# Four-layer GNN stack: the copy and the remainder of a head's turned probabilities in one operation per engine instead of two

**Trace summary.** The page is one execution under the profiler, slowest core; times in us unless marked ns, Lnnn a source line. Parts: engine busy times, 40 slices in busy tenths (PEclk is TensorE's granted clock), DMA queues, the critical chain, the costliest instruction groups (busy, mean ns, idle before and its releaser), DMA issues.

```text
span 604.5 us, 9478 instructions
## 1 busy us (share of the span) xinstructions
PE 583.7 (97%) x3486; PEld 540.2 (89%) x3486; DVE 407.0 (67%) x758; ACT 271.3 (45%) x452; POOL 220.6 (36%) x253
## 2 busy tenths in 40 slices
PE   3999999999999999999999999999989999999996
PEld 2899999999999997778999999888779999888785
DVE  6999996676688668998878643433795333525455
ACT  4433225333354449997245545322364333424211
POOL 5957888875859925666001000000010000000013
PEclk9999999999999999999999999999999999999999
DMA  9996657679985793002546454534163334553002
GB/s 228 318 332 130 124 113 132 124 171 238 250 173 154 118 158 54 2 2 36 122 115 113 111 158 134 172 106 137 36 104 101 110 111 132 165 177 113 1 23 82
DMA packets 109228, 78.24 MB, mean 129 GB/s; under 512 B 46713, under 2 KB 101860, under 8 KB 109184
## 3 DMA queue, kind: packets, MB, share of 16 engines
q1 hardware_dynamic: 95872, 62.21, 38.4%
q0 software_dynamic: 13104, 15.42, 14.7%
q10 hardware_dynamic: 208, 0.03, 0.0%
HBM read 70.68 MB, written 6.96 MB: 128 GB/s over the span
## 4 chain that ended last, share of the span: by engine, by line
PE 83%; DVE 8%; ACT 5%; issue 2%; DMA 1%; SPq 0%; DVEq 0%; ACTq 0%
PE ps L1335 24%; PE ps L1337 24%; PE ps L1336 24%; PE ps L1428 3%; ACT b_hi L735 2%; DVE b_lo L1039 2%; PE ps L1614 1%; PE ps L1629 1%; DMA x_sb<-in_x_dram 1%; DVE stats L910 1%; PE ps L1379 1%; PE ps L1684 1%; DVE x_sb L1215 1%; ACT tmp L728 1%; DVE b_lo L1206 1%
## 5 line engine op out<-in xcount | busy, mean ns | idle before, releaser
L1335 PE MATMUL ps<-a_hi,ring_hi 128*128 128x384 f32 (+1 forms) x320 | 107.4, 336 | 0.5 <-DVE a_lo L953 0.5
L1337 PE MATMUL ps<-a_lo,ring_hi 128*128 128x384 f32 (+1 forms) x320 | 107.0, 334 | 0.0
L1336 PE MATMUL ps<-a_hi,ring_lo 128*128 128x384 f32 (+1 forms) x320 | 106.9, 334 | 0.0
L904 DVE TENSOR_TENSOR ring_lo<-raw,ring_hi 128x1024 fp32r<-128x1024 f32 (+2 forms) x56 | 67.2, 1219 | 54.6 <-ACT ring_hi L597 54.4
L597 ACT ACTIVATE ring_hi<-raw 128x1024 fp32r<-128x1024 f32 (+2 forms) x56 | 57.5, 1046 | 57.7 <-PE ps L1337 57.7
L490 POOL DMA_INDIRECT cells<-rows,place x48 | 74.4, 1550 | 21.3 <-issue 11.3
L897 DVE STREAM_TRANSPOSE ps<-raw 128x1024 f32<-128x1024 f32 x56 | 69.9, 1250 | 0.3
L906 DVE TENSOR_TENSOR ring_lo<-ps,ring_hi 128x1024 fp32r<-128x1024 f32 x56 | 67.2, 1203 | 3.9 <-ACT ring_hi L602 3.9
L1336 PE MATMUL ps<-ring_hi,d_act 128*128 128x512 f32 (+2 forms) x172 | 66.1, 384 | 0.0
L1335 PE MATMUL ps<-b_hi,ring_hi 128*128 128x384 f32 x192 | 64.7, 337 | 0.0
L1337 PE MATMUL ps<-b_lo,ring_hi 128*128 128x384 f32 x192 | 64.2, 334 | 0.0
(11 more groups left out here) (263 smaller groups left out, 1317.0 us busy)
## 6 DMA issues: line engine op xcount, KB each, us to landing
raw<-in_L_gnn_W_dram SPq DMA_DIRECT2D x22, 512.0 KB, 3.6
raw<-in_L_gnn_W_self_dram SPq DMA_DIRECT2D x16, 512.0 KB, 4.1
raw<-in_L_gnn_W_neigh_dram SPq DMA_DIRECT2D x16, 512.0 KB, 3.9
cells<-d_act POOLq DMA_DIRECT2D x24, 192.0 KB, 6.7
raw<-in_L_gnn_wq_dram SPq DMA_DIRECT2D x32, 128.0 KB, 4.5
raw<-in_L_gnn_wiq_dram SPq DMA_DIRECT2D x32, 128.0 KB, 5.7
raw<-in_L_gnn_wk_dram SPq DMA_DIRECT2D x32, 128.0 KB, 2.6
raw<-in_L_gnn_wik_dram SPq DMA_DIRECT2D x32, 128.0 KB, 3.0
```

The costliest lines, as they stand in the source:

```text
L904: eng.tensor_tensor(d, r, as32(h), ALU.subtract).then_inc(w_lo, 1)
L1335: eng.matmul(out_, l[0], r[0], start=first, stop=False)
L1336: eng.matmul(out_, l[1], r[0], start=False, stop=False)
L1337: return eng.matmul(out_, l[0], r[1], start=False, stop=last)
```

**Old kernel.**

| | before |
|---|---|
| time, median of three | 606.18 us |
| profiled execution | 606.27 us |
| its span | 604.5 us |
| TensorE busy over the span | 583.7 us (97%) |
| VectorE, ScalarE, GpSimd busy over the span | 407.0, 271.3, 220.6 us |
| busy from 250 to 260 us: PE, DVE, ACT, POOL | 9.63, 9.71, 9.73, 5.51 us |
| turning of a head starts, middle of the stage | 250.74, 254.83, 257.93 us |
| turning starts, last four heads | 272.34, 276.18, 279.62, 282.46 us |
| copies of turned blocks, first and last start | 231.5 and 284.4 us |

**Computes.**

```python
q2 = (q @ wiq.T + biq).reshape(N, H, D).transpose(1, 0, 2)   # N=384, H=16, D=64; k2 and v2 alike
scores = jnp.einsum('hnd,hmd->hnm', q2, k2) * scale + mask[None]
attn = jax.nn.softmax(scores, axis=-1)
out = jnp.einsum('hnm,hmd->hnd', attn, v2)
out = out.transpose(1, 0, 2).reshape(N, OUT_F)
return out @ wo.T + bo
```

**Patch.**

`probs_hi` on ScalarE and `probs_lo` on VectorE each took blocks 0 and 1 with one operation and block 2 with a second. Each now takes all three with one operation, after waiting for all three; its semaphore goes up by three at once. Nothing else is changed.

```diff
             def probs_hi(h):
-                for j, n in ((0, 2), (2, 1)):
+                for j, n in ((0, NT),):
                     eng.wait_ge(pt_up, h * NT + j + n)
                     k = h % 2 * NT + j
                     eng.activation(b_t[0][:, k:k + n, :], ps[:, 4 + j:4 + j + n, 0:N], ACT.Copy).then_inc(pt_hi, n)
...
             def probs_lo(h):
-                for j, n in ((0, 2), (2, 1)):
+                for j, n in ((0, NT),):
                     eng.wait_ge(pt_hi, h * NT + j + n)
                     k = h % 2 * NT + j
                     eng.tensor_tensor(b_t[1][:, k:k + n, :], ps[:, 4 + j:4 + j + n, 0:N],
```

**Predicted.** The prediction took the interlocking in-order queues of the nearly full ScalarE, VectorE and TensorE to bound the attention stage: 606.2 + 3.6 (six pairs of heads) + 3 (last three heads) = 612.8 us, range 609.5 to 615.5.

**Effect.** New time over old: 1.0168, so slower.

With the change the kernel takes 616.35 us (616.03 to 617.41, four runs) against 606.41 us in the runs beside it: ratio 1.0168, 95% interval 1.0153 to 1.0182, or 9.94 us more. The profiled execution took 616.37 us, its span 614.5 us.

The account below looks back on a forecast made before the run.

Parts of the forecast that it names:

- The saving of 0.06 us an engine and head: Attention stage: one 1152-column operation takes about 1.13 us (ScalarE) and 1.36 us (VectorE), against 1.19 and 1.42 us for pairs.
- The serial step of about 3.9 us: Each head: turning 1.20, copying 1.13, subtracting 1.36 and hand-overs 0.25 us run whole, one after another, against 3.6 us before.
- The sum over heads 0 to 12: Attention stage before the last three heads: two serial heads take 7.8 us, a pair loses 0.6 us, six pairs 3.6 us.
- The last heads: Last three heads, third block turned behind output projection: steps of 3.4, 2.8, 3.1 us become 4.8, 4.1, 4; about 3 us lost.
- Nothing is taken back later: After the attention stage: TensorE goes on and has no slack there to win back the stage's loss.
- The other side: Attention stage: hand-overs stay hidden, both engines gain 0.06 us on each of 16 heads, 605.2 us; faster by over 0.2%: chance 0.06.

**Why the prediction had the direction and the mechanism, and a loss too small by a third.**

The kernel went from 606.41 to 616.35 us, 9.94 us more; the forecast was 612.8 us, 6.6 us more, with 615.5 us as its upper end. The times by stretch below are those of the attention stage, from the turning of head 0 to the product of head 15 with its values: 56.94 us before, 66.98 us after.

**Main cause.** Turning, copying and subtracting a head's three blocks share three PSUM banks. With two operations on each engine they overlap by block; with one each they run strictly one after the other, and the next head's turning waits for the last of them. The step from head to head became 3.95 us (1.29 turning, 1.24 copy, 1.42 remainder), where two heads took 7.19 us in the middle and 2.9 us each at the start. This is shown by a run: with two operations kept on each engine and only the waits and reports made whole for all three blocks, the kernel took 617.17 us, the step was 3.94 us and the stage 66.87 us.

**The saving of 0.06 us an engine and head: right in the records, worthless in time.** An operation of 1152 columns took 1.134 us on ScalarE and 1.358 us on VectorE, where pairs took 1.19 and 1.42 us. But the kernel with pairs and whole waits ran at the same step (3.94 against 3.95 us), and the busy time of the stage fell by 0.34 us on ScalarE and 0.13 us on VectorE, where 16 heads of 0.06 us are 0.96 us.

**The serial step of about 3.9 us: right, but rounded down.** The forecast's own terms (1.20, 1.13, 1.36 and 0.25 us) add up to 3.94 us, and 3.95 us was measured. Rounded to 3.9 it gave a loss of 0.6 us a pair of heads; with 3.94 it would have been 0.69 us, and 0.70 to 0.71 us was measured. The rounding took 0.5 us from the sum over the middle.

**The sum over heads 0 to 12: the first term that failed.** It was put at six pairs of 0.6 us, 3.6 us. Measured from the turning of head 0 to that of head 13: 5.69 us. The middle, heads 2 to 12, gave 3.50 us, five pairs of 0.70. The step that failed was to take the middle's mean of 3.6 us a head for all of them: the first two steps took only 2.90 and 2.92 us before the change, as the ring parted into blocks took 0.97 + 0.92 + 1.01 us there, and they lost 2.08 us, where a pair had been put at 0.6.

**The last heads: the second term that failed.** It was put at about 3 us for the last three steps; 4.35 us was measured. Here the forecast's own figures do not give its sum: steps of 3.4, 2.8 and 3.1 us that become 4.8, 4.1 and 4 us lose 3.6 us, not 3. The copy's wait for a third block turned behind the output projection was there as forecast (steps of 5.02 and 4.31 us where 3.44 and 2.84 stood, forecast 4.8 and 4.1); turning that block first gave back 2.16 us of the stage. The last step was taken as one of about 3.1 us that loses 0.9, an estimate that had not been read from the trace. It was 5.01 us long, up to the product of the last head, and lost 1.30 us, because VectorE's queue holds the sum of the head before behind the later remainder. With the last head alone put back to two operations it was 5.01 us again.

Together: of the 3.44 us by which the stage lost more than the 6.6 us forecast, 1.48 us are the first two steps, 0.75 us the sizes of the last three, 1.1 us the two slips in the adding, and 0.11 us the step from head 12 to 13.

**Nothing is taken back later: right.** Behind the stage both kernels take 317 us (317.03 and 316.94).

**The other side did not come.** The hand-overs were to hide behind masks and exponentials, for 605.2 us. They did not: over the stage VectorE stood idle 12.0 us ahead of its merged operations and ScalarE 9.8 us, where it was 1.3 and 1.0 us before. Whether the saving would count if the order stayed was not tried; no run gave the heads a second set of banks.

The Trainium skill (Perfetto Trace Analysis, Optimizing Scalar/DVE Operations) says that grouping into larger operations can improve throughput if the engine is saturated, and that breaking instructions up may let work finish sooner if ScalarE and VectorE are not saturated but cause bubbles on other engines. Here both engines were 97% busy from 250 to 260 us, which is the first case, and grouping did not help all the same: it gave 0.06 us on an engine and head in the records and cost 0.35 us and more a head on the ring.

With the copy alone merged the kernel took 613.11 us, with the remainder alone 612.91 us, both more than expected: 7.28 and 5.80 us of the stage. I had compared new chains of about 3.6 us with a mean step of 3.6 us and found no loss. But the old steps alternated between 4.09 and 3.10 us, and each of these chains lengthened the short one, to 3.55 and 3.68 us, while the long one stayed (4.11) or shrank a little (3.90).

**What to carry to other kernels.**

Before merging operations that pass a buffer along, add up the ring as it would be without overlap (producer, each reader, back to the producer, with hand-overs) and hold it against every single step of the loop, the first and last ones too, and not against the mean alone. If the sum is above the shortest step, expect a loss there, however busy the engines are and however little the operations themselves take. The comparison is a guide and not exact, since a long step beside a lengthened short one can shrink: taken step by step it gives 4.09 + 3.55 = 7.64, 4.09 + 3.68 = 7.77 and 4.09 + 3.95 = 8.04 us for a pair of middle heads with the copy, the remainder and both merged, and 7.66, 7.58 and 7.90 us were measured. Twice the ring gives the last of the three (7.90 us), but falls short of the other two (7.10 and 7.36 us). Where a block is produced late on purpose, a reader that takes all blocks at once inherits that lateness.

**What the runs showed of the hardware.**

- A merged operation can save less than its record says. On ScalarE, 1.29 to 1.30 us passed from the start of the turning to the start of the copy with one operation of 1152 columns, and 1.23 to 1.24 us with a first operation of 768 columns behind the same wait for all three blocks. This 0.06 us cancels the 0.06 us that the pair of copies takes longer. The size alone does not settle it on VectorE: behind one whole copy, the remainder started 1.23 to 1.24 us after the copy's start with 1152 columns as with 768. Why the larger copy starts later was not tried.
- Two operations of one engine back to back cost nearly nothing over one: 1.19 against 1.134 us on ScalarE and 1.42 against 1.358 us on VectorE, though the single records (805 + 484 and 951 + 544 ns) add up to 1.29 and 1.50 us; so the second starts before the first one's record ends.
- The start of the attention stage lay between 230.0 and 231.6 us in the profiled executions of eight kernels whose program ahead of it is the same. Executions of one kernel differ as much (611.57 to 613.13 us with the remainder alone merged). Differences under 1 us between such kernels are better read from the stage than from the total.
